# Expert layers with slots padded to 128 per expert instead of 256: 68 and 20 tiles in place of 71 and 23

## The edit

An expert's slots are padded to a multiple of 128 (P), so that the two columns of 128 slots in a tile may have different experts. The table of experts has one entry for each column, the hidden product is made for each column by itself, and TensorE and VectorE read two expert numbers where they read one. The output product keeps its matmuls, with the down matrix of each column's expert. The loop of the first layer runs one round fewer, with four tiles behind it, not three. Two constants that are no longer used, or were not used, go.

```diff
@@ -1165,7 +1165,7 @@
 
 def most_tiles(k):
 
-    return (k * T + E * (RT - 1)) // RT
+    return -(-((k * T + E * (P - 1)) // P) // (RT // P))
 
 
 class Routed:
@@ -1177,7 +1177,7 @@
 
         self.k, self.tiles = k, most_tiles(k)
         self.columns = self.tiles * RT // P
-        self.expert = sb("expert", [P, self.tiles], U32)
+        self.expert = sb("expert", [P, self.columns], U32)
         self.token = sb("token", [P, self.columns], U32)
 
 
@@ -1187,23 +1187,23 @@
     def __init__(self, sb, routed):
         self.routed = routed
         self.in_tile, self.slot_of, self.own = (sb(n, [P, NB, E]) for n in ("tile_rows", "slot_of", "own_slot"))
-        self.rows, self.start, self.end = (sb(n, [P, E]) for n in ("rows", "start", "end"))
+        self.rows, self.start, self.end, self.end_column = (sb(n, [P, E]) for n in ("rows", "start", "end", "end_column"))
         self.padded, self.slot = sb("padded", [P, E], U32), sb("slot", [P, routed.k, NB])
-        self.passed, self.expert = sb("passed", [P, routed.tiles, E]), sb("expert_f", [P, routed.tiles])
+        self.passed, self.expert = sb("passed", [P, routed.columns, E], F16), sb("expert_f", [P, routed.columns])
 
     def starts(self, dve, link, mem, BEFORE, TILES):
 
 
-        tiles = self.routed.tiles
+        columns = self.routed.columns
         link(dve.tensor_copy(self.in_tile[:], TILES[:]))
         for e in range(E):
             last = dve.tensor_tensor_scan(self.slot_of[:, :, e], self.in_tile[:, :, e], mem.zeros32, 0.0,
                                           ALU.add, ALU.add)
         link(last)
 
-        link(dve.tensor_scalar(self.rows[:], self.slot_of[:, NB - 1, :], float(RT - 1), None, ALU.add))
+        link(dve.tensor_scalar(self.rows[:], self.slot_of[:, NB - 1, :], float(P - 1), None, ALU.add))
         link(dve.tensor_copy(self.padded[:], self.rows[:]))
-        link(dve.tensor_scalar(self.padded[:], self.padded[:], ~(RT - 1) & 0xffffffff, None, ALU.bitwise_and))
+        link(dve.tensor_scalar(self.padded[:], self.padded[:], ~(P - 1) & 0xffffffff, None, ALU.bitwise_and))
         link(dve.tensor_copy(self.rows[:], self.padded[:]))
         link(dve.tensor_tensor_scan(self.end[:], self.rows[:], mem.zeros32[:, 0:E], 0.0, ALU.add, ALU.add))
         link(dve.tensor_tensor(self.start[:], self.end[:], self.rows[:], ALU.subtract))
@@ -1212,8 +1212,9 @@
         link(dve.tensor_tensor(self.slot_of[:], self.slot_of[:],
                                self.start[:].unsqueeze(1).to_broadcast([P, NB, E]), ALU.add))
 
-        link(dve.tensor_tensor(self.passed[:], mem.tile_start[:, 0:tiles].unsqueeze(2).to_broadcast([P, tiles, E]),
-                               self.end[:].unsqueeze(1).to_broadcast([P, tiles, E]), ALU.is_ge))
+        link(dve.tensor_scalar(self.end_column[:], self.end[:], 1.0 / P, None, ALU.mult))
+        link(dve.tensor_tensor(self.passed[:], mem.counting[:, 0:columns].unsqueeze(2).to_broadcast([P, columns, E]),
+                               self.end_column[:].unsqueeze(1).to_broadcast([P, columns, E]), ALU.is_ge))
         link(dve.tensor_reduce(self.expert[:], self.passed[:], AX.X, ALU.add))
         link(dve.tensor_scalar(self.routed.expert[:], self.expert[:], float(E - 1), None, ALU.min))
 
@@ -1606,7 +1607,7 @@
             stats, moments = sb("stats", [P, TB, 6]), [sb(f"moments{u}", [P, TB, 2]) for u in range(2)]
             vare, rstd, shift = ([sb(f"{n}{u}", [P, TB]) for u in range(2)] for n in ("vare", "rstd", "shift"))
         block = ctx.enter_context(nc.Block())
-        assert NT % 4 == 3 and G % 2 == 0 and TB == 2
+        assert G % 2 == 0 and TB == 2
 
         def over_tiles(eng, step):
 
@@ -1619,14 +1620,16 @@
             step(0, 0, 0, 3, first=True)
             for s in range(1, RING):
                 step(s, 0, s, 3)
-            with eng.Fori(0, (NT - RING - 3) // RING) as i:
+            rounds = (NT - 3) // RING - 1
+            with eng.Fori(0, rounds) as i:
                 for u in range(RING):
                     step(RING * i + RING + u, i + 1, u, 3)
-            for u in range(3):
-                step(NT - 3 + u, NT // RING, u, 2 - u)
-
-        def expert_of(eng, s):
-            return eng.value_load(routed.expert[0:1, bass.ds(s, 1)], min_val=0, max_val=E - 1)
+            for s in range(RING * (rounds + 1), NT):
+                step(s, s // RING, s % RING, min(3, NT - 1 - s))
+
+        def experts_of(eng, s):
+            return [eng.value_load(routed.expert[0:1, bass.ds(s * TB + t, 1)], min_val=0, max_val=E - 1)
+                    for t in range(TB)]
 
         @block.gpsimd
         def _(pool):
@@ -1694,28 +1697,29 @@
                 last.then_inc(xT_done, 1)
 
             def hidden(s, u):
-                e = expert_of(pe, s)
+                experts = experts_of(pe, s)
                 after(pe, x_low, s + 1)
                 for g in range(G):
                     bank = HB[(G * u + g) % 4]
                     after(pe, h_high, G * s + g - 3)
                     for m in (2 * g, 2 * g + 1):
-                        for db in range(DB):
-                            last = product(pe, bank[:, m % 2, :], of_expert(up, db, e, slice(m * P, (m + 1) * P)),
-                                           (xT[u % 2].hi[:, db, :], xT[u % 2].lo[:, db, :]),
-                                           start=(db == 0), stop=(db == DB - 1))
+                        for t, e in enumerate(experts):
+                            tok = slice(t * P, (t + 1) * P)
+                            for db in range(DB):
+                                last = product(pe, bank[:, m % 2, tok], of_expert(up, db, e, slice(m * P, (m + 1) * P)),
+                                               (xT[u % 2].hi[:, db, tok], xT[u % 2].lo[:, db, tok]),
+                                               start=(db == 0), stop=(db == DB - 1))
                     last.then_inc(h_done, 1)
 
             def output(s, u):
-                e = expert_of(pe, s)
+                experts = experts_of(pe, s)
                 after(pe, h_low, G * s + G)
                 after(pe, y_ready, s)
                 for m in range(MB):
-                    w = of_expert(down, m, e, slice(0, D))
-                    for t in range(TB):
+                    for t, e in enumerate(experts):
                         tok = slice(t * P, (t + 1) * P)
-                        last = product(pe, YB[:, t, 0:D], (hT[u % 2].hi[:, m, tok], hT[u % 2].lo[:, m, tok]), w,
-                                       start=(m == 0), stop=(m == MB - 1))
+                        last = product(pe, YB[:, t, 0:D], (hT[u % 2].hi[:, m, tok], hT[u % 2].lo[:, m, tok]),
+                                       of_expert(down, m, e, slice(0, D)), start=(m == 0), stop=(m == MB - 1))
                 last.then_inc(y_done, 1)
 
             def step(s, k, u, more, first=False):
@@ -1783,9 +1787,11 @@
                         .then_inc(h_low, 1)
 
             def take_gate(s, u):
-                e = expert_of(dve, s)
+                experts = experts_of(dve, s)
                 after(dve, xT_done, s + 1)
-                dve.tensor_copy(gate[u][:], rows[u][:, :, bass.ds(e + D, 1)]).then_inc(gate_ready, 1)
+                for t, e in enumerate(experts):
+                    done = dve.tensor_copy(gate[u][:, t, :], rows[u][:, t, bass.ds(e + D, 1)])
+                done.then_inc(gate_ready, 1)
 
             def step(s, k, u, more, first=False):
                 if out_rows is not None and not first:
...
```

More of the change, by code:

```diff
@@ L2248, in constants @@
         "causal": np.where(c <= r, 0.0, MASKED),
-        "head_mask": np.arange(P)[:, None] // DH == np.arange(HH)[None, :],
         "half_mask": np.arange(P)[:, None] // DH % HG == np.arange(HG)[None, :],
@@ L2258, in constants @@
         "rising8": np.broadcast_to(E - np.arange(E), (P, E)),
-        "tile_start": np.broadcast_to(RT * np.arange(most_tiles(TOPK)), (P, most_tiles(TOPK))),
         "lower8": np.broadcast_to((np.arange(E)[None, :] < np.arange(E)[:, None]).reshape(1, E * E), (P, E * E)),
@@ L2292, in decoder @@
         mem.minus_low = constant("minus_low")
-        mem.head_mask, mem.half_mask = constant("head_mask"), constant("half_mask")
+        mem.half_mask = constant("half_mask")
         mem.neg_half, mem.zeros32, mem.rising8 = constant("neg_half"), constant("zeros32"), constant("rising8")
-        mem.eps, mem.tile_start = constant("eps"), constant("tile_start")
+        mem.eps = constant("eps")
         mem.counting, mem.token_value, mem.spare_row = (constant(n) for n in ("counting", "token_value", "spare_row"))
```

## What the kernel has to compute

```python
def _L0_ffn_ref(x, router_w, up_w, down_w):
    ...
    topk_weights, topk_indices = jax.lax.top_k(routing_weights, K)      # K = 4 of E = 8
    topk_weights = topk_weights / jnp.sum(topk_weights, axis=-1, keepdims=True)
    h = jnp.einsum('bsd,edh->bseh', x, up_w)                            # D = 256, H = 1024
    h = jax.nn.gelu(h)
    expert_outputs = jnp.einsum('bseh,ehd->bsed', h, down_w)
    gathered = jnp.take_along_axis(expert_outputs, topk_indices[:, :, :, None], axis=2)
    output = jnp.sum(topk_weights[:, :, :, None] * gathered, axis=2)
    return output
...
def _L1_ffn_ref(x, Wg, W1, W2):
    ...
    for e in range(E):                                                  # F = 512
        gate = jnp.where(tok2exp == e, weights, 0.0)
        h = jax.nn.gelu(xt @ W1[e], approximate=False) @ W2[e]
        out = out + gate[:, None] * h
    return out.reshape(B, S, D)
```

## Where the time went without the edit

| what | value |
|---|---|
| median of three runs | 2850.75 us (2847.87 to 2858.95) |
| the profiled execution: its time, and its span | 2849.2 us, 2847.4 us |
| TensorE (PE) busy, mean granted clock | 2052.5 us (72%), 0.834 |
| VectorE (DVE), GpSimd (POOL), ScalarE (ACT) busy | 1840.6, 1298.8, 1129.9 us |
| first expert layer, 1600 to 1700 us: PE, DVE, ACT, POOL busy; clock | 100.00, 41.10, 45.95, 51.58 us of 100; 1.00 |
| window attention, 2000 to 2060 us: PE busy; clock | 42.75 us of 60; 1.00 |
| second expert layer, 2750 to 2800 us: PE, DVE, ACT, POOL busy; clock | 42.17, 28.81, 24.67, 30.77 us of 50; 1.00 |

### Its profile

One profiled execution on the slowest core, in us unless ns is written; L12 is line 12 of the kernel. 1 busy time (PEld: TensorE's weight loads), 2 busy tenths in 40 slices (PEclk: granted clock), 3 DMA queues, 4 the chain that ended last, 5 costly groups with the idle time before them and its releaser, 6 DMA issues. The chain is left out here.

```text
span 2847.4 us, 60714 instructions
## 1 busy us (share of the span) xinstructions
PE 2052.5 (72%) x21300; PEld 1652.6 (58%) x21301; DVE 1840.6 (65%) x3208; ACT 1129.9 (40%) x1880; POOL 1298.8 (46%) x1140
## 2 busy tenths in 40 slices
PE   5666666487877127999999999947757788711585
PEld 3444444365655016999999999936635666511474
DVE  6999998478886794434444434356647888756554
ACT  2333323255554213444444444434425555420343
POOL 4555454345443643545454545432124554450464
PEclk7677677689997558999999999968979999855798
DMA  2000000100000642333232323230010000051120
GB/s 65 16 22 15 15 22 8 34 13 11 14 8 1 207 149 39 49 50 48 49 49 49 50 48 50 43 72 12 0 33 13 12 11 11 1 177 61 54 70 26
DMA packets 94501, 119.35 MB, mean 42 GB/s; under 512 B 10620, under 2 KB 82943, under 8 KB 94400
## 3 DMA queue, kind: packets, MB, share of 16 engines
q0 software_dynamic: 31680, 48.25, 9.6%
q1 hardware_dynamic: 53920, 60.55, 6.8%
q10 hardware_dynamic: 8800, 9.18, 1.0%
HBM read 77.56 MB, written 42.21 MB: 42 GB/s over the span
## 5 line engine op out<-in xcount | busy, mean ns | idle before, releaser
L1673 POOL DMA_INDIRECT x_kept<-L_y,L_token x142 | 251.1, 1769 | 353.7 <-DVE L_gate L1788 234.5
L1782 DVE TENSOR_TENSOR L_hT_lo<-L_h,L_hT_hi 128x512 f16<-128x512 f32 x330 | 228.6, 693 | 227.1 <-ACT L_hT_hi L1748 227.1
L219 PE MATMUL L_YB<-L_down_hi,L_hT_hi 128*128 x1320 | 360.7, 273 | 15.3 <-DVE L_r L1807 14.1
L219 PE MATMUL L_HB<-L_xT_hi,L_up_hi 128*128 128x256 f16 x1320 | 361.6, 274 | 11.4 <-DVE L_xT_lo L1776 11.4
L220 PE MATMUL L_HB<-L_xT_lo,L_up_hi 128*128 128x256 f16 x1320 | 361.4, 274 | 0.0
L221 PE MATMUL L_HB<-L_xT_hi,L_up_lo 128*128 128x256 f16 x1320 | 361.2, 274 | 0.0
L220 PE MATMUL L_YB<-L_down_lo,L_hT_hi 128*128 x1320 | 360.5, 273 | 0.0
L221 PE MATMUL L_YB<-L_down_hi,L_hT_lo 128*128 x1320 | 360.5, 273 | 0.0
L1643 POOL DMA_INDIRECT L_rows<-gated_rows,L_token x188 | 188.1, 1001 | 189.5 <-SPq L1581 133.0
L1738 ACT ACTIVATE L_xT_hi<-L_XB 128x512 f16<-128x512 f32 x94 | 56.4, 600 | 471.9 <-PE L_XB L1692 323.2
L1747 ACT ACTIVATE L_h<-L_HB 128x512 f32<-128x512 f32 x330 | 196.5, 596 | 99.3 <-PE L_HB L221 90.0
(11 more groups left out here) (450 smaller groups left out, 6405.7 us busy)
## 6 DMA issues: line engine op xcount, KB each, us to landing
gated_rows<-L_x ACTq DMA_DIRECT2D x2, 4224.0 KB, 17.0
x_kept<-L_x SPq DMA_DIRECT2D x2, 4096.0 KB, 14.6
r_raw<-in_L_ffn_up_w SPq DMA_DIRECT2D x16, 512.0 KB, 4.2
r_raw<-in_L_ffn_down_w SPq DMA_DIRECT2D x16, 512.0 KB, 4.4
r_raw<-in_L_ffn_W SPq DMA_DIRECT2D x16, 512.0 KB, 4.0
ga_xt<-in_xT SPq DMA_DIRECT2D x16, 256.0 KB, 2.9
ga_xb<-in_x SPq DMA_DIRECT2D x16, 256.0 KB, 2.8
L0x_ct<-in_ctxT SPq DMA_DIRECT2D x16, 256.0 KB, 2.7
```

The source lines that it names most:

```text
L219: pe.matmul(out, s_hi, m_hi, start=start, stop=False)
L1673: pool.indirect_dma_start(x_rows, token(s, t), y[s % RING][:, t, :], None, compute_op=ALU.add).then_inc(added, 16)
L1782: dve.tensor_tensor(hT[u % 2].lo[:, 2 * g:2 * g + 2, :], h32[g % 2][:], high, ALU.subtract)\
```

## A guess before measuring

TensorE was taken to bound the first expert layer, a loop through ScalarE and VectorE the second. 2850.75 - 54 (tiles) + 12.5 (9.5 for 128-wide matmuls, 3 for reads) = about 2809 us, range 2790 to 2885.

## Timing with the edit

Slower: a run takes 13.6% more time than it did.

The change made the kernel 13.6% slower: 3239.63 us (3227.0 to 3245.53, four runs) against 2849.31 us (2846.5 to 2858.95), a ratio of 1.1358 with a 95% interval of 1.1326 to 1.1390. The profiled execution took 3245.53 us, its span is 3243.7 us.

The account below looks back on a forecast made before the run.

Parts of the forecast that it names:

- The gain: Both expert layers: three tiles fewer in each, worth 32.7 us in the first and 21.3 us in the second, together 54 us.
- The 128-wide matmuls: First expert layer's hidden product: 96 matmuls at 56 ns take 5.4 us a tile, giving 9.5 us back over 68 tiles.
- that TensorE can be fed at 56 ns with an address for each column: First layer's hidden product: assumed to keep the window attention's 56 ns pace despite computed expert addresses; break-even near 62 ns.
- the way to the other side: Slower case, chance 0.20: computing expert addresses holds hidden matmuls to 70 ns; 68 tiles lose 101 us, about 2898 us.
- that the queue hides the second read, for 3 us: TensorE's second read of an expert number: the queue was expected to hide most of it, with 3 us allowed.
- The second layer: A loop through ScalarE and VectorE sets 7.1 us a tile; three tiles save 21.3 us; TensorE's waits hide its added work.

## Review

### Why the prediction was wrong

The prediction was 2809 us, in a range of 2790 to 2885 us; the kernel took 3239.6 us. The main cause of the slowdown is TensorE's own instruction stream. The changed kernel computes a weight address for each column of 128 slots, so its hidden product has two register steps for every three matmuls that are only 56 ns long, and reads two expert numbers ahead of each product. With the hidden weights at fixed addresses, and no number to read for them, the kernel took 2862.6 us instead of 3239.6 us, with every matmul in place; of these 377 us, about 115 are the loop's, told below.

- **The gain was right.** Three tiles fewer in each layer were to be worth 54 us. With 68 and 20 tiles and nothing else changed for TensorE, the kernel took 2793.9 us against 2848.3 us, 54.5 us less.
- **The 128-wide matmuls were right by themselves.** They were costed at 56 ns, from a stage with fixed addresses. Split in two columns that share a computed address, the hidden product ran at 5.36 us for 96 matmuls, 56 ns each, and the kernel took 2863.8 us, 14 us over before.
- **The step that failed: that TensorE can be fed at 56 ns with an address for each column.** The prediction named this as the way to the other side, but gave it 0.20 and priced it at 70 ns a matmul, 2898 us. With one address for each column the stream settles at 0.24 us for three matmuls, 80 ns each; at 256 columns the same steps were hidden, as three matmuls took 0.33 us. This alone, in the old tiling of 71 and 23 tiles, made 3051.9 us of 2863.8 us. In that run the first ten groups of a hidden product still came every 0.17 us and only the later ones every 0.24 us: the stream had gained a lead during the slower output product, and spent it. Where it is behind, the two register steps take 60 and 95 ns to the next weight load, 155 of a group's 237 ns. The Trainium skill (Perfetto Trace Analysis, section "Sequencer Loop") says that an engine instruction is pushed into a queue, while a control instruction is executed by the sequencer itself. The lead and the fixed pace behind it agree with that.
- **The second step that failed: that the queue hides the second read, for 3 us.** It hides reads only while the stream is ahead. With a second read for each product, and output addresses for each column, but the hidden product 256 wide, the kernel took 2884.2 us, 35 us over before, and the output product started 0.35 us late in a tile. With a hidden product 128 wide at fixed addresses 1.0 us passed ahead of the output product. In the changed kernel, where no lead is left at the end of the hidden product, 1.7 us pass, 67 times: each read takes 0.64 us of the stream.
- **What was not seen: the loop's code.** The loop of four tiles grew by 192 matmuls and their address steps, and each of its returns now shows a wait of about 2.0 us and one of 1.2 us on TensorE with nothing to wait for, while the instruction queue moved 205 packets, not 66. The clock fell as well: to 0.50 right behind each return, where TensorE had stood still for those two waits, with a mean of 0.88 from 1500 to 1600 us, and in 28 of 68 tiles an output product of about 6.8 us instead of 5.1. With the first layer written out, the kernel took 3124.4 us, 115 us less. The waits ahead of the transposes and of the hidden product that went with the loop come to 48 us in the waits view, and 22 of the 28 slow output products to about 36 us. The rest is in a hidden product of 7.8 us instead of 8.1 and a shorter wait ahead of the output product; four tiles written out also have 34 register steps fewer. Six slow output products stayed without the loop, and three came before its first return, so the returns are not the whole reason for the clock. Three other kernels had as many matmuls in the loop, 592, but fewer address steps: 1376 to 1569 TensorE instructions in a round, where the changed kernel has 1658. They moved 72 to 77 packets and had no such wait, so it isn't the matmuls alone that bring it on. The Trainium skill (Runtime: NRT & Kernel Launch, section "Instruction fetch mechanics") says that a taken branch to code outside the current window of two pages waits for that code to be fetched, and that code is fetched in blocks of 16 KiB, 256 instructions. The trace agrees on the blocks and the branch: 3.36 MB in 205 packets is 16.4 KB each, and the waits went with the loop. It does not agree on two pages, which would be 512 instructions: rounds of 1376 to 1569 instructions returned without a wait.
- **The second layer was misjudged as well.** TensorE's waits there were to hide its share. The hidden product grew from 2.5 to 3.9 us in a tile, and 1.5 us passed ahead of the output product, so a tile went from 7.1 to 8.9 us: 20 tiles at 8.9 are 178 us, 23 at 7.1 were 163 us. The gain of 21 us became a loss of about 15.

As a sum from the totals, which come from two sessions with the kernel before at 2849.6 and 2848.3 us: 2848 - 54 (tiles) = 2794; + 69 for 128-wide hidden matmuls and two reads and addresses per output = 2863; + 262 for the addresses and reads of the hidden product, with the first layer written out = 3124; + 115 for the loop = 3240.

What stays open: how the 262 us divide between the second read and the addresses wasn't tried in the new tiling; in the old one, addresses for each column with a single read cost 188 us. The two runs with fixed hidden addresses and with an address for each column from one read were measured once each; the differences drawn from them are far larger than the spread of the other kernels. That the waits at the loop's return are fetching is inferred from the packets and from their going when the loop went; why the clock falls in some tiles and not in others is open.

### What to carry to other kernels

When matmuls are made shorter, count what stands between them in the engine's own instruction stream: here two register steps for three matmuls were free at 109 ns a matmul and set an 80 ns pace at 56 ns. Take the pace from rows with the same kind of addresses; a pace from fixed addresses is only a lower bound. And look at how long a loop's body becomes: here a round of 1658 TensorE instructions had waits at every return, one of 1569 had none.

### What the runs showed of the hardware

- Three 128-wide 16-bit matmuls with two register steps between take 0.24 us; with half as many steps they take 0.17 us, the pace of fixed addresses.
- Reading one number into a register showed as 0.60 us on VectorE, two as 1.22 us: they don't overlap. On TensorE a read takes 0.64 us of the instruction stream: 0.95 us passed ahead of the output product with one read and a late stream, 1.7 us with two.
- At the lower clock the address steps are covered again: behind one return of the loop the granted clock was 0.50 (1.2 GHz) from 1582.6 to 1584 us, and the hidden matmuls came evenly every 0.107 us (1582.85 to 1583.81 us, nine in 0.96 us).
